# AdaLN transformer block on eight cores: reordered loads of x, key copies, statistics, weight maxima and down products

### Which function is being tuned?

```python
mod = (silu(c) @ wmod).reshape(B, 6, 1, -1)          # wmod 512 x 3072
sa, ca, ga, sb, cb, gb = (mod[:, i] for i in range(6))
ga, gb = sign(g) * maximum(abs(g), 0.25)             # for each of the two
h = layernorm(x) * (1 + ca) + sa                     # x: 2 x 1024 x 512
x = x + ga * attention(h, Wqkv, Wproj, bproj)        # tokens mixed over the batch: 32 heads of 32
h = layernorm(x) * (1 + cb) + sb
# weights: (int32 - 128) * scale per row, HID 1408
x = x + gb * down(silu(gate(h)) * up(h))
```

### Which lines change?

Four things move and none is added or removed. (1) SyncE issues the load of chunk 2 and the copies of chunk 0's keys and queries before the loads of the gate modulations GA and GB; the load of chunk 3 stays behind GA and GB. (2) VectorE takes half of chunk 1's statistics before the first key evacuation and the rest after it (before: after the first and the second key evacuation), and normalises half of chunk 1 before the query evacuation and half behind it (before: all behind). (3) Of the two row groups of chunk 3's keys that SyncE copied, ScalarE's queue copies one. (4) The reduction of the weight maxima, with its DMA, follows the last converted piece instead of the last unit. In the feed-forward the down products of the second 128 tokens run one tile later than those of the first, and the last products of the first 128 tokens end two products earlier against those of the second.

```diff
-NORM_AT = (("Q", 0, 0), ("K", 1, 0), ("V", 1, 1))
+NORM_AT = (("K", 1, 0), ("V", 1, 1))
@@ sync
         load_w(KINDS.index("V"))
-        load_mod(GA)
-        load_mod(GB)
         load_x(2)
         restack_keys(sp, 0, range(2))
         restack_queries(sp, 0, range(1))
+        load_mod(GA)
+        load_mod(GB)
         load_x(3)
         restack_keys(sp, 1, range(2))
...
-        restack_keys(sp, 3, range(2))
+        restack_keys(sp, 3, range(1))
@@ tensor
-                if ht >= 2:
-                    for tt in range(OT):
-                        down(ht - 2, tt)
-            for tt in range(OT):
-                down(HT - 2, tt)
-
-            for tt in range(OT):
-                down(HT - 1, tt).then_inc(down_done, 1)
+                down(ht - 2, 0)
+                if ht > 2:
+                    down(ht - 3, 1)
+            down(HT - 2, 0)
+            down(HT - 3, 1)
+            down(HT - 1, 0).then_inc(down_done, 1)
+            down(HT - 2, 1)
+            down(HT - 1, 1).then_inc(down_done, 1)
@@ scalar
                 evacuate(USE_AT[use])
+                if use == ("K", NCH - 1, NHG - 1):
+                    restack_keys(act, NCH - 1, range(1, 2))
@@ vector
-        def norm_x(ch):
+        def norm_x(ch, tiles=range(CT)):
             dve.wait_ge(rstd_ready, ch + 1)
-            for i in range(CT):
+            for i in tiles:
...
-            last.then_inc(xn_ready, 1)
+            if tiles[-1] == CT - 1:
+                last.then_inc(xn_ready, 1)
...
         low_w(1)
+        stats_x(1, range(CT // 2))
...
+                if use == ("Q", 0, 0):
+                    norm_x(1, range(CT // 2))
                 evacuate(USE_AT[use])
-                if use[:2] == ("K", 0):
-                    stats_x(1, range(use[2] * CT // 2, (use[2] + 1) * CT // 2))
+                if use == ("K", 0, 0):
+                    stats_x(1, range(CT // 2, CT))
+                if use == ("Q", 0, 0):
+                    norm_x(1, range(CT // 2, CT))
                 if use in NORM_AT:
-                    norm_x(1 + NORM_AT.index(use))
+                    norm_x(2 + NORM_AT.index(use))
...
-        largest_weights()
+            if u == max(PIECES_IN):
+                largest_weights()
         find_width()
```

### What did one profiled run look like?

One profiled execution on the slowest core, in us unless ns is written; L12 is line 12 of the kernel. 1 busy time (PEld: TensorE's weight loads), 2 busy tenths in 40 slices (PEclk: granted clock), 3 DMA queues, 4 the chain that ended last, 5 costly groups with the idle time before them and its releaser, 6 DMA issues.

```text
span 202.1 us, 4506 instructions; the slowest of 8 cores (200.5 to 202.1 us)
## 1 busy us (share of the span) xinstructions
PE 187.0 (93%) x1446; PEld 147.3 (73%) x1446; DVE 133.6 (66%) x263; ACT 93.4 (46%) x132; POOL 103.2 (51%) x94
## 2 busy tenths in 40 slices
PE   5989897996999999999989999999999989999990
PEld 5957587985776998686846667566676689999980
DVE  5453975877968578688869995996982884111024
ACT  4935722530961662242288475665747045223320
POOL 7820048224480339048579888898983223222122
PEclk9999999999999999999999999999999999999998
DMA  5999999993977289999939800693000000000003
GB/s 111 305 306 313 361 326 206 231 275 84 230 227 208 49 219 219 269 315 280 204 85 277 322 14 0 214 335 131 3 3 0 3 3 0 3 0 0 2 3 107
DMA packets 8920, 31.53 MB, mean 156 GB/s; under 512 B 2112, under 2 KB 3648, under 8 KB 7104
## 3 DMA queue, kind: packets, MB, share of 16 engines
q1 hardware_dynamic: 6512, 24.91, 42.7%
q10 hardware_dynamic: 1360, 3.68, 5.9%
q0 software_dynamic: 1024, 2.62, 5.9%
HBM read 22.82 MB, written 0.52 MB: 116 GB/s over the span
## 4 chain that ended last, share of the span: by engine, by line
PE 58%; DMA 12%; DVE 7%; issue 6%; POOL 5%; ACT 5%; SPq 4%; ACTq 1%; POOLq 0%; DVEq 0%
PE S L739 8%; PE S L585 7%; PE A L598 6%; DMA wmod_sb<-wmod 5%; PE M L554 5%; PE M L749 5%; DMA q_stack<-q_stage 4%; PE A L478 4%; SPq L291 3%; PE S L463 3%; POOL hT_lo L1213 2%; DMA k_stack<-stage 2%; PE A L614 2%; PE A L489 2%; PE A L470 2%
## 5 line engine op out<-in xcount | busy, mean ns | idle before, releaser
L992 DVE TENSOR_REDUCE half_max<-M 128x1 f32<-128x512 f32 x64 | 42.3, 687 | 13.5 <-PE M L554 12.4
L1260 POOL TENSOR_TENSOR psum<-probs 128x1024 f32<-128x1024 f32 x15 | 35.7, 2386 | 5.5 <-ACT probs L908 4.5
L908 ACT ACTIVATE probs<-S 128x1024 f32<-128x1024 f32 x32 | 31.2, 1025 | 14.6 <-PE S L585 12.8
L554 PE MATMUL M<-k_stack,q_stack 96*128 96x512 f32 x64 | 26.0, 426 | 3.4 <-DMA q_stack<-q_stage 1.9
L585 PEld LDWEIGHTS S<-q_stack,k_stack 97*128 97x128 f32 x128 | 16.4, 189 | 5.4 <-issue 5.2
L1068 DVE TENSOR_SCALAR_CACHE_REDUCE ffn_w_r<-ffn_int 128x704 fp32r<-128x704 uint32 x24 | 20.2, 881 | 0.0
L585 PE MATMUL S<-q_stack,k_stack 97*128 97x256 f32 x128 | 19.5, 292 | 0.6 <-ACT probs L908 0.6
L739 PEld LDWEIGHTS S<-xs,ffn_w_r 128*128 128x128 f32 x144 | 18.4, 190 | 0.7
L739 PE MATMUL S<-xs,ffn_w_r 128*128 128x256 f32 x144 | 18.6, 282 | 0.0
L554 PEld LDWEIGHTS M<-k_stack,q_stack 96*128 96x128 f32 x64 | 11.5, 188 | 9.6 <-issue 9.2
L1170 DVE SCALAR_TENSOR_TENSOR gated<-S,su_col,gsil 128x256 f32<-128x256 f32 x10 | 4.8, 483 | 20.2 <-PE S L739 19.1
(11 more groups left out here) (140 smaller groups left out, 388.3 us busy)
## 6 DMA issues: line engine op xcount, KB each, us to landing
wmod_sb<-wmod SPq DMA_DIRECT2D x6, 1024.0 KB, 11.4
xin<-x SPq DMA_DIRECT2D x4, 1024.0 KB, 11.6
k_stack<-stage SPq DMA_DIRECT2D x32, 128.0 KB, 4.4
ffn_int<-wg ACTq DMA_DIRECT2D x1, 2816.0 KB, 16.5
ffn_int<-wu SPq DMA_DIRECT2D x1, 2816.0 KB, 14.1
ffn_int<-wd SPq DMA_DIRECT2D x1, 2816.0 KB, 12.3
k_stack<-stage POOLq DMA_DIRECT2D x16, 128.0 KB, 4.5
wp_raw<-wproj SPq DMA_DIRECT2D x1, 1024.0 KB, 7.8
```

The lines of the kernel that those rows point to most:

```text
L554: pe.matmul(M[:, n % 2, :], q_stack[b][0:STACK, hg, h, qt * P:(qt + 1) * P], k_stack[b][0:STACK, hg, h, half * BANK:(half + 1) * BANK], st ...
L908: nc.scalar.activation(probs[:, u % PSLOTS, :, :].rearrange("p h t -> p (h t)"), S[:, u % 2 * 2:u % 2 * 2 + 2, :].rearrange("p h t -> p (h ...
L992: nc.vector.tensor_reduce(half_max[:, g, h, qt, half:half + 1], M[:, n % 2, :], AX.X, ALU.max).then_inc(max_done, 1)
L1260: nc.gpsimd.tensor_tensor(psum2[:, j % 2, :, :], probs[:, 2 * j % PSLOTS, :, :], probs[:, (2 * j + 1) % PSLOTS, :, :], ALU.add).then_inc(p ...
```

### How fast was the old version?

| | |
|---|---|
| median of 3 runs | 205.83 us (204.25 to 207.62) |
| profiled execution, its own time | 203.68 us |
| its span, slowest core | 202.1 us (cores 200.5 to 202.1) |
| granted TensorE clock, by core | 0.990 to 0.998 |
| TensorE matmul / VectorE / ScalarE / GpSimd busy | 93% / 66% / 46% / 51% |
| TensorE in 40 slices (tenths) | 5989897996999999999989999999989999989990 |
| DMA, GB/s, slices 1 to 10 (5.05 us each) | 111 305 306 313 361 326 206 231 275 84 |

### Faster or slower?

The kernel now needs 2.6% more time.

The changed kernel takes 210.62 us (median of 4 runs, 210.46 to 212.12) against 206.18 us for the kernel before (204.25 to 207.62): ratio 1.026, 95% interval 1.017 to 1.036. It is slower, clear of the noise; whether by more than 2% the interval leaves open. Medians here are over all executions, while ratios and intervals leave out those in the slower state of the chip, in which the cores of one die run at a lower granted clock, so that a ratio need not be the quotient of the medians beside it. The profiled execution took 210.46 us, with a span of 208.9 us on core 6. The spans of the cores, between 200.5 and 202.1 us before, now spread over almost 9 us.

What follows compares the result with a forecast made beforehand. TensorE, 93% busy, was taken to bound the kernel nearly everywhere. Gains of 0.7 + 1.3 + 0.6 + 0.4 + 0.3 = 3.3 us, less 0.3 us for chunk 3, net 3.0 us of 205.83: 202.8 us, range 200.3 to 205.2.

Steps and rivals of the forecast that it cites:

- charge for a late chunk 3: Chunk 3 of x lands at 48 to 52 us; VectorE stands in its statistics while TensorE needs maxima: 0.3 us lost on average.
- The transfer: Loads of GA, GB and chunk 3, 3 MB together: at about 300 GB/s they need 10 us.
- The issue: GA, GB and chunk 3 are issued nearly together at 37 to 41 us, beside ScalarE's own copies.
- own case for a slower time: Chunk 3 lands at 55 us or later, VectorE's statistics block the maxima for 5 us: 207.5 us; slower had chance 0.05.
- 1.0 us wait for the normalised chunk 1: TensorE's wait in chunk 1: statistics ending about 1.5 us earlier start the normalisation earlier; 0.7 us expected back.
- round trip of the weight maxima: Took 2.03 us, holding VectorE's last reciprocals until 156.25 us; only the wait for the last low part goes: 0.4 us.
- wait for the query copies: First round of the stacks: TensorE waited 1.9 us; emptier queues with GA and GB behind the copies win 1.3 us.
- key copies: Key copies of chunk 3: two queues in place of one win 0.6 us of 0.7 us.
- down products: Feed-forward tail: the first half ends 0.5 us earlier, the second at the same time; 0.3 us won.

### Why was the prediction wrong?

The prediction was 202.8 us, in a range of 200.3 to 205.2 us, with a chance of 0.05 for a time more than 2% slower; the kernel took 210.62 us, 2.6% over the one before by the ratio.

**The main cause.** In the new order of SyncE's loads, chunk 3 of x was issued behind the two gate modulations and landed after the moment when VectorE comes to its statistics. VectorE stood 2.0 to 6.7 us before an instruction whose data had not come, with row maxima behind it that TensorE needed. With this order undone and everything else of the change kept, the kernel took 202.33 us against 205.1 us (ratio 0.985); with this order put alone into the kernel before, it took 210.83 us against 205.1 us (1.0245). On the slowest core of the changed kernel the 9.7 us that separate it from the same core with the order undone can be laid out, as an estimate from the traces: 6.0 us more of waits for maxima (7.7 against 1.7) and about 1.8 us of half clock (3.6 us of work at 1.2 GHz), both from the order of loads, and 1.8 us of wait for an evacuation of keys that ran later on that core, which the order does not explain.

**The step that failed.** The prediction saw the mechanism and sized it wrongly. The term that failed is its charge for a late chunk 3: it put the landing at 48 to 52 us and took 0.3 us off the gain for it. Landing, read from the start of the statistics where VectorE waited, was at 52.0 us on the best core and at 58.2 us on the worst, and on the worst core it cost 7.8 us by the estimate above. Three sizes were off, the transfer most of all:

- The transfer. 10 us were assumed for the 3 MB of the three loads, at a rate of 300 GB/s. From the issue of the first to the landing of chunk 3 it took 11.7 us on the best core and 16.1 us on the slowest; chunk 3 alone took 10.5 to 15.0 us, against 6.0 to 8.0 us before, when no other large load was beside it. On the slowest core the DMA engines were busy nearly all of the 15 us and moved 261 GB/s on average, 3.91 MB in all, so copies of keys went with the loads and had no place in the sum. Before, the gate modulations were issued from 13 us on, ahead of chunk 2; on that core the new order leaves 46 GB/s from 25 to 30 us, where 346 GB/s had been moved, and puts the 2 MB where copies and chunk 3 already compete. The Trainium skill, "DMA: Bandwidth & Descriptors" (Queues, rings and completion order), says that a DMA engine takes the descriptors of a ring in order; the trace agrees. On the slowest core the gate modulations landed 7.2 and 10.0 us after their issue, and chunk 3, issued 1.1 us after the first of them, landed last. With chunk 3 issued first, it took 5.4 to 8.5 us and the gate modulations 7.2 to 15.6 us.
- The issue. The prediction assumed that the three loads would go out at 37 to 41 us. Chunk 3 was issued at 40.4 to 43.2 us, against 38.9 to 40.9 us before. In front of it in SyncE's program stand, before and after, twelve small copies, which on the slowest core ran from 31.16 to 41.9 us. They began at 28.5 to 29.4 us before and at 29.2 to 31.2 us after, since the second key evacuation, for which they wait, now followed all the statistics of chunk 1, and on the slowest core also because the query weights, which VectorE splits ahead of the statistics, landed only at 24.58 us. This is the smaller part: with the new order of loads put alone into the kernel before, chunk 3 was issued at 40.0 to 41.2 us and the loss was there.
- The core. The charge was an average, but the time is that of the slowest of eight cores. Where one core waits 2.0 us and others 6.7 us, the 6.7 us count.

**What was left out.** No term stood for the clock. After its stop of 6.4 us TensorE worked some 3.6 us at half speed (granted clock 0.50 from 60 to 63 us, 0.58 on average from 63 to 66 us). On the core where VectorE waited 2.0 us and TensorE 1.6 us the clock stayed at 1.00; on the core where TensorE waited 2.9 us it was 0.54 in the 3 us that followed. So the longer waits of this kernel cost more than their length. The prediction's own case for a slower time, chunk 3 at 55 us or later and VectorE's statistics in the way for 5 us, is what happened on the slowest cores: four saw chunk 3 after 55 us, and three of them waited 6.2 to 6.7 us. It had been priced at 207.5 us, and it is the case that sets the time: 210.62 us.

**What was right.** Gains of 3.3 us were forecast for all moves together, 1.3 us of them from the new order. Without the new order, the remaining moves gave 2.8 us by the medians, 3.1 us by the ratio, where the forecast left 2.0 us for them; that the whole comes near 3.3 us is therefore partly luck. Two terms can be seen in the traces: the 1.0 us wait for the normalised chunk 1 is gone, and so is the round trip of the weight maxima from the chain. But one term was tied to the wrong move: the wait for the query copies, put down to the order of loads with 1.3 us, is gone also where the old order of loads is kept with the other moves, and with the new order alone it stands on three cores, at 1.1 to 3.1 us. In the kernel with the old order and the other moves TensorE waited 0.5 to 1.1 us for maxima at that place instead (before, the three cores without the wait for copies showed 0.8 to 1.1 us too), so part of this gain only changed its name. How the rest divides among statistics, key copies, maxima and down products was not measured one by one.

### What carries over to other kernels?

When a load moves behind others, do not ask whether the queue can carry the bytes; write down when it is issued (with the small DMAs ahead of it in the issuing engine's program), when it lands on the worst core, and which instruction first waits for it. If that instruction stands in an in-order engine ahead of work that the bounding engine needs, a late load stops both, and a stop of several microseconds also costs clock. Ask too what the moved load leaves behind: here it left a stretch of 5 us in which the DMA engines moved almost nothing. Put loads in the order of their first use: with chunk 3 ahead of the gate modulations the same three loads cost little (203.09 us against 205.1 us).

### What did the runs show of the hardware?

- The half clock after a stop. With waits of 6.4 us and 3.6 us TensorE's granted clock was 0.50 in the windows that followed, and it returned to 1.00 once work had gone on. After a wait of 2.9 us it was 0.54; with the wait for maxima of 1.6 us on the best core it stayed at 1.00.
- Cores that run the same program saw the same load land over 6 us apart: 52.0 us on core 7, 58.2 us on core 6, although it was issued at 41.4 and 43.1 us: it took 10.5 and 15.0 us. In the profiled execution before the change the spans of the cores lay within 1.6 us of each other, in seven further ones within 2.7 to 4.8 us; in the four with the late load they lay 6.3 to 8.7 us apart.
- The same 1 MB load landed 6.0 to 8.0 us after its issue with no large load beside it, and 10.5 to 15.0 us after it behind two others of 1 MB on the same issuing engine; put in front of them, 5.4 to 8.5 us.
- Issuing a small copy occupied SyncE for 0.59 to 1.9 us, so that twelve of them held back a 1 MB load by 10.8 us.
